# A graph attention layer on one core: the layer norm moved behind the projection, and four steps of masks and the fc1 split made during it

## Chip, core and metric

The kernel runs on one core of a Trainium2 chip. The metric is the device time of one execution in microseconds, the median of the runs shown; less is better.

## What is computed

One graph attention layer on 8192 nodes of 512 features, with a dense 8192 x 8192 adjacency matrix, and an MLP behind it (sizes are those of the arrays given):

```python
h = _layernorm(x, ln1_g, ln1_b)            # x: 8192 x 512
Wh = h @ W                                 # 8192 x 64
f_src = Wh @ a[:F_OUT, 0]
f_dst = Wh @ a[F_OUT:, 0]
e = f_src[:, None] + f_dst[None, :]
e = jnp.where(e >= 0, e, ALPHA * e)
att = jax.nn.softmax(jnp.where(adj > 0, e, MASK_VAL), axis=1)
h_prime = att @ Wh
x = x + h_prime @ fc_w.T + fc_b
h2 = _layernorm(x, ln2_g, ln2_b)
m = jax.nn.gelu(h2 @ fc1_w.T + fc1_b, approximate=False)
return x + m @ fc2_w.T + fc2_b
```

## The kernel before

Work is ordered by hand: each engine has its own instruction stream, and semaphores join them. TensorE is called PE, its weight loads PEld, VectorE DVE, ScalarE ACT, GpSimd POOL; SyncE (SP) issues all DMAs.

Stage 1 goes over 16 groups of 512 rows (`NB`). SP loads a group of x into one of four buffers `xin` (1 MB). DVE takes mean and variance (`group_stats`, `group_variance`), POOL the power -1/2, and DVE normalises the rows in place (`group_rows`). PE transposes them in 128 x 128 pieces into four banks (`transpose_group`, line 783), ACT writes them out with gain and bias of the norm (L431, tile `ht`, one buffer), and PE multiplies with W (`project`, line 797), where two more columns of W hold W times the two halves of a, so that f_src and f_dst come out as columns 64 and 65. Each quarter of `project(g)` is followed by a quarter of the transposes of group g+1. ACT copies the product to `wh_all` and `sd` (`keep`).

Then come the handover and the attention. The softmax splits into a positive and a negative branch of the leaky ReLU: an edge is in one or the other by the sign of f_src + f_dst, and in each branch the exponential is a product of a row and a column factor. So each branch needs a 0/1 mask (of a step: two tiles of 128 source columns by 512 destination rows, 32 steps a block, 16 blocks) and weights `wpos`, `wneg`: Wh times the column factor, split in a rounded high part (ACT, `high_weights`, L456) and the rest (DVE, `low_weights`, L598). The full products before the split are `full_pos` and `full_neg`; DVE makes the first of four pieces (L574), POOL the others. The handover holds the maximum of f_dst, four exponentials, the first piece and the splitting of the denominators' weights into three bf16 terms (L583, L589). PE also sums Wh over all nodes there, with 128 instructions of one column (line 824); the mean serves in the projection fc.

For a step k DVE compares scores with a threshold (`sign`, L663, two instructions) and multiplies with the adjacency tile (`mask_sign`, L673); ACT makes the two masks from that (`mask_pair`, L462 and L463, four buffers); PE multiplies (`attention`, lines 837, 838) and, every second step, adds the denominators (line 847). SP keeps four adjacency tiles of 512 KB in flight. During block 0 the other pieces of the weights are split (`WEIGHTS_AT`), fc1 and fc2 are loaded through one staging area `stage` one after the other (`STAGE1_AT`, `STAGE2_AT`) and split by DVE, fc2 by POOL too (`prepare`), and PE multiplies fc1 with the second norm's bias by one-column instructions (line 927, steps 10 to 17). From step 33 on the previous block is evacuated, normalised and goes through the MLP, by tables of step numbers that the change leaves alone.

## Time and profile before

| | us |
|---|---|
| median of 3 runs (1751.87 to 1757.49) | 1752.34 |
| profiled execution | 1752.89 |
| its span, first to last instruction | 1751.1 |
| PE busy | 1662.7 (95%) |
| DVE busy | 1528.4 (87%) |
| ACT busy | 1326.7 (76%) |
| POOL busy | 347.9 (20%) |

A time row below starts with its start in us from the first instruction, then its duration in us, the engine and the line; in brackets stands how long the engine had been idle before, and what ended that. Busy shares are means over stages with different limits, so the stretches are read one by one.

### The profile page before, as it was taken

To read this page: it belongs to the slowest core of one execution; us is meant where nothing else is said; L and a number is where in the kernel's file an instruction comes from. 1 tells how busy PE (TensorE), PEld (TensorE's weight loads), DVE (VectorE), ACT (ScalarE), POOL (GpSimd) and SP (SyncE) were. 2 spreads that over 40 slices of the span, in tenths; PEclk is the share of its full clock that TensorE was granted. 3 is DMA by queue.
4 is the path that set the end of the run, shared out by engine and by line. 5 is a ranking of instruction groups with operands and counts; after the bars stand their busy time and mean duration, and the time that the engine had idled before them with its cause. 6 is when DMAs were issued, how large, how long until landed. Compare 5 with 4: busy or idle time off the path is not lost.

```text
span 1751.1 us, 27849 instructions
## 1 busy us (share of the span) xinstructions
PE 1662.7 (95%) x10350; PEld 1252.2 (72%) x10382; DVE 1528.4 (87%) x2375; ACT 1326.7 (76%) x1778; POOL 347.9 (20%) x350
## 2 busy tenths in 40 slices
PE   6977778999999999999999999999999999999998
PEld 5974435777777777777777777777777777777787
DVE  7869899998989999999999899999999998989822
ACT  3546588888888888888888888888888888888732
POOL 1130101222222121222221222221211222222222
PEclk9976589999999999999999999999999999999999
DMA  5515566565665666565656566566666565666410
GB/s 203 195 56 202 196 219 217 196 199 193 193 213 193 211 193 219 196 211 192 213 180 209 187 207 212 194 208 198 210 203 210 193 202 189 195 210 193 145 49 25
DMA packets 90977, 329.49 MB, mean 188 GB/s; under 512 B 11157, under 2 KB 11349, under 8 KB 88794
## 3 DMA queue, kind: packets, MB, share of 16 engines
q1 hardware_dynamic: 90842, 327.71, 56.5%
q8 instruction: 82, 1.34, 0.3%
q14 instruction: 53, 0.43, 0.1%
HBM read 310.86 MB, written 16.81 MB: 187 GB/s over the span
## 4 chain that ended last, share of the span: by engine, by line
PE 89%; DVE 6%; issue 2%; DMA 1%; ACT 1%; SPq 0%; DVEq 0%; POOLq 0%; POOL 0%; ACTq 0%; PEldq 0%
PE bank L915 22%; PE bank L899 21%; PE bank L837 13%; PE bank L838 13%; PE bank L847 8%; PE bank L797 3%; PE bank L880 3%; DVE arena L673 2%; PE bank L888 2%; PE bank L783 1%; PE bank L861 1%; DVE arena L663 1%; PE bank L910 1%; DMA arena<-in_fc_wt 1%; DMA arena<-in_adj_tiles 1%
## 5 line engine op out<-in xcount | busy, mean ns | idle before, releaser
L462 ACT ACTIVATE mpos<-arena 128x1024 fp32r<-128x1024 bf16 x512 | 543.0, 1061 | 286.2 <-PE bank L847 181.2
L673 DVE SCALAR_TENSOR_TENSOR arena<-arena 128x1024 bf16<-128x1024 int32 x512 | 694.1, 1356 | 22.9 <-DVE arena L685 7.1
L663 DVE TENSOR_SCALAR arena<-arena,negd 128x512 bf16<-128x512 f32 x1024 | 485.3, 515 | 74.6 <-ACT mneg L463 70.6
L463 ACT ACTIVATE mneg<-arena 128x1024 fp32r<-128x1024 bf16 x512 | 535.8, 1047 | 0.0
L837 PE MATMUL bank<-mpos,wpos 128*128 128x512 f32 x1024 | 456.6, 446 | 43.7 <-ACT mneg L463 25.2
L838 PE MATMUL bank<-mneg,wneg 128*128 128x512 f32 x1024 | 413.9, 404 | 0.0
L402 POOL TENSOR_TENSOR m_lo<-arena,m_hi 128x256 fp32r<-128x256 f32 x256 | 222.3, 868 | 900.2 <-ACT m_hi L481 899.2
L837 PEld LDWEIGHTS bank<-mpos,wpos 128*128 128x128 f32 x1024 | 199.6, 195 | 119.0 <-issue 38.4
L838 PEld LDWEIGHTS bank<-mneg,wneg 128*128 128x128 f32 x1024 | 200.7, 196 | 44.9 <-issue 14.4
L915 PE MATMUL bank<-fc_hi,m_hi 128*128 128x512 f32 x512 | 227.6, 445 | 3.0 <-PE bank L847 2.5
L915 PE MATMUL bank<-fc_lo,m_hi 128*128 128x512 f32 x512 | 201.5, 394 | 0.0
L915 PE MATMUL bank<-fc_hi,m_lo 128*128 128x512 f32 x512 | 201.3, 393 | 0.0
L899 PEld LDWEIGHTS bank<-h_hi,fc_hi 128*128 128x128 f32 x1024 | 153.7, 189 | 33.7 <-issue 7.4
L915 PEld LDWEIGHTS bank<-fc_hi,m_hi 128*128 128x128 f32 x512 | 95.9, 187 | 100.7 <-issue 82.4
L899 PE MATMUL bank<-h_hi,fc_hi 128*128 128x256 f32 x1024 | 166.2, 284 | 0.9 <-PE bank L915 0.9
L899 PE MATMUL bank<-h_lo,fc_hi 128*128 128x256 f32 x1024 | 164.4, 283 | 0.0
L899 PE MATMUL bank<-h_hi,fc_lo 128*128 128x256 f32 x1024 | 164.1, 283 | 0.0
L847 PE MATMUL bank<-mneg,den_neg 128*3 128x512 bf16 x1024 | 162.2, 396 | 0.0
L847 PE MATMUL bank<-mpos,den_pos 128*3 128x512 bf16 x1024 | 162.1, 396 | 0.0
L479 ACT ACTIVATE arena<-bank,fc_bias 128x256 f32<-128x256 f32 x256 | 117.9, 460 | 55.4 <-PE bank L915 41.5
L397 POOL TENSOR_TENSOR rstd<-var_eps,minus_half 128x1 f32<-128x1 f32 x64 | 93.2, 1456 | 319.0 <-DVE var_eps L726 319.0
L899 PEld LDWEIGHTS bank<-h_lo,fc_hi 128*128 128x128 f32 x1024 | 140.9, 191 | 0.0
(112 smaller groups left out, 1590.7 us busy)
## 6 DMA issues: line engine op xcount, KB each, us to landing
arena<-in_adj_tiles SPq DMA_DIRECT2D x512, 512.0 KB, 3.5
xin<-in_x SPq DMA_DIRECT2D x16, 1024.0 KB, 4.9
arena<-in_x SPq DMA_DIRECT2D x32, 512.0 KB, 5.7
out<-arena SPq DMA_DIRECT2D x32, 512.0 KB, 5.5
arena<-s_dram SPq DMA_DIRECT2D x16, 256.0 KB, 4.7
arena<-in_fc_wt SPq DMA_DIRECT2D x2, 2048.0 KB, 9.4
arena<-in_w SPq DMA_DIRECT2D x1, 128.0 KB
arena<-in_w_t SPq DMA_DIRECT2D x1, 128.0 KB
```

The lines of the kernel that those rows point to most:

```text
L397: pool.tensor_tensor(rstd[:, t:t + 1], var_eps[:, t:t + 1], minus_half[:, t:t + 1], ALU.pow).then_inc(rstd2, 1)
L402: pool.tensor_tensor(m_lo[:, h % 2, :], gl[:, h % 2, :], m_hi[:, h % 2, :].bitcast(F32), ALU.subtract).then_inc(m_made, 1)
L462: act.activation(mpos[:, k % RM, :], src, ACT.Relu, scale=2.0).then_inc(masks, 1)
L463: act.activation(mneg[:, k % RM, :], src, ACT.Relu, scale=-2.0).then_inc(masks, 1)
L479: act.activation(gl[:, h % 2, :], ps_f[h % 2][:, 0:SUB], ACT.Gelu, bias=fc1_bias[:, h:h + 1])
L663: ins = dve.tensor_scalar(sign_ring[:, k % RS, u * BLK:(u + 1) * BLK], s_bc[:, ib % 2, :], negd[:, j:j + 1], 0.5, ALU.is_ge, ALU.subtract)
L673: dve.scalar_tensor_tensor(out=sign_ring[:, k % RS, :], in0=adj_ring[:, k % RA, :], scalar=0.0, in1=sign_ring[:, k % RS, :], op0=ALU.is_gt ...
L837: pe.matmul(ps_pos[:, :], wpos[:, j, :], mpos[:, r, cut], start=(j == 0), stop=(j == NT - 1))
L838: pe.matmul(ps_neg[:, :], wneg[:, j, :], mneg[:, r, cut], start=(j == 0), stop=(j == NT - 1))
L847: ins = pe.matmul(ps_den[o:o + 3, :], dw[:, j, :], half, start=(p == 0), stop=(p == NQ - 1), tile_position=(0, o))
L899: ins = pe.matmul(ps_f[h % 2][:, 0:SUB], wt[:, k, cut], v[:, k, :], start=(i == 0), stop=(i == 3 * KT - 1))
L915: ins = pe.matmul(ps_y[t][:, :], m[:, h % 2, cut], wt[:, h, :], start=False, stop=(h == HT - 1 and i == 2))
```

## The change

W is loaded first, with six small loads that ACT issues. DVE scales W's rows with the norm's gain and bias, PE sums the columns (a product with ones), and DVE subtracts the column means: `wc`. PE now transposes raw x, ACT copies it (two buffers `ht`), and PE multiplies it with `wc`, which removes the row mean; DVE then multiplies each product row with the reciprocal deviation and adds the bias row (`group_rows`, four instructions on 66 columns that read PSUM), straight into `wh_all`. The statistics are still taken from x, but nothing of the transposes waits for them. All 16 transposes of group g+1 stand ahead of the product of group g.

Inside the stage stand now also: the load of fc1, its high halves on ACT (`FC1_HI_AT`) and low halves on DVE (`FC1_LO_AT`), the scores of the first 512 rows (by way of DRAM, as before) and the masks of steps 0 to 3 (`EARLY_AT`). The weights come in five pieces, the first of 8 tiles of 64, all made by DVE (`full_weights`). The sum of Wh stands in steps 2 to 9 (`MEAN_AT`). fc2 has a buffer of its own, is loaded at step 8 and split in steps 36 to 41 by ACT and DVE. POOL keeps the powers and the MLP's part.

The core of the diff:

```diff
-WEIGHTS_AT = (0, 1, 3, 5)
-STAGE1_AT = 10
-FC1_PREP_AT = 10
+
+EARLY = 4
+FC1_RAW_AFTER = 5
+ADJ_AFTER = 6
+S0_AT = 2
+NEGD0_AT = 2
+FC1_HI_AT = (5, 7, 9, 11)
+FC1_LO_AT = (6, 8, 10, 12)
+EARLY_AT = (7, 9, 11, 13)
+
+FULL_AT = (4, 6, 9, 12)
+LOW_AT = (5, 8, 11, 14)
+MEAN_AT = 2
 BIAS_MM_AT = 10
+FC2_RAW_AT = 8
+MEAN_COL_AT = 14
 ROW3_AT = 14
 BIAS3_AT = 16
-STAGE2_AT = 21
-FC2_PREP_AT = 22
-MEAN_ROW_AT = 8
-FCW_AT = 14
+MEAN_ROW_AT = 17
+FCW_AT = 20
+FC1_BIAS_AT = 22
+FC2_HI_AT = (36, 37, 38, 39)
+FC2_LO_AT = (38, 39, 40, 41)
...
-            for k in range(RA):
-                load_adj(k)
+            for g in range(NB):
+                if g >= RX:
+                    sp.wait_ge(xin_read, g + 1 - RX)
+                    sp.wait_ge(xin_free, g + 1 - RX)
+                sp.dma_start(xin[g % RX], x[g]).then_inc(xin_in[g % RX], 16)
+                if g == FC1_RAW_AFTER:
+                    sp.dma_start(fc1_raw, fc1_wt.rearrange("(k p) n -> p k n", p=P)).then_inc(fc1_in, 16)
+                if g == ADJ_AFTER - 1:
+                    sp.wait_ge(s0_sb, 1)
+                    sp.dma_start(s_dram[0, 0:BLK].rearrange("(t p) -> t p", p=P), s0_rows).then_inc(s0_out, 16)
+                if g == ADJ_AFTER:
+                    sp.wait_ge(s0_out, 16)
+                    sp.dma_start(s_bc[:, 0, :], s_dram[0:1, 0:BLK].broadcast_to([P, BLK])).then_inc(s_in[0], 16)
+                if ADJ_AFTER <= g < ADJ_AFTER + EARLY:
+                    load_adj(g - ADJ_AFTER)
+
...
-                if k == STAGE1_AT:
-                    sp.wait_ge(weights_made, NT // WT)
+                if k == FC2_RAW_AT:
+                    sp.dma_start(fc2_raw, fc2_wt.rearrange("(k p) n -> p k n", p=P)).then_inc(fc2_in, 16)
+                if k == ROW3_AT:
+                    sp.wait_ge(weights_made, len(CHUNKS))
                     sp.wait_ge(mean_ps, 1)
-                    sp.dma_start(stage1, fc1_wt.rearrange("(k p) n -> p k n", p=P)).then_inc(stage1_in, 16)
-                if k == STAGE2_AT:
-                    sp.wait_ge(stage1_read, 1)
-                    sp.wait_ge(bias_mm, 1)
-                    sp.dma_start(stage2, fc2_wt.rearrange("(k p) n -> p k n", p=P)).then_inc(stage2_in, 16)
...
-
-            pool.wait_ge(wh_sb, 2 * NB + 4)
-            pool.wait_ge(exps_set, 2)
-            for p in range(1, NT // WT):
-                for c in range(2):
-                    tiles = slice(p * WT, (p + 1) * WT)
-                    pool.tensor_tensor(full[c][:, tiles, :], wh_all[:, tiles, :],
-                                       bd[:, c, tiles].unsqueeze(2).broadcast_to([P, WT, F]), ALU.mult
-                                       ).then_inc(full_made, 1)
-
-
-            pool.wait_ge(prep_chain, KT + 1)
-            pool.tensor_tensor(fc2_lo[:, 0:HT // 2, :], stage2[:, 0:HT // 2, :],
-                               fc2_hi[:, 0:HT // 2, :].bitcast(F32), ALU.subtract).then_inc(stage2_read, 1)
...
+            for dst, src in ((w_rows, w_t), (a2[:, :], a), (ident[:, :], ident_in),
+                             (wsb[:, :, 0:F], w.rearrange("(k p) n -> p k n", p=P)),
+                             (g1[:, :], ln1_g), (b1[:, :], ln1_b)):
+                act.dma_start(dst, src).then_inc(first_in, 16)
+            for dst, src in ((g2[:, :], ln2_g), (b2[:, :], ln2_b), (fc1b[:, :], fc1_b),
+                             (fcw[0:F, :], fc_wt), (fcw[F:F + 2, :], fc_b.broadcast_to([2, D]))):
+                act.dma_start(dst, src).then_inc(consts_in, 16)
...
+            for g in range(NB):
+                for k in range(KT):
+                    act.wait_ge(xt1, g * KT + (k + 1))
+                    if g >= 2 and k == 0:
+                        act.wait_ge(wh_ps, g - 1)
+                    act.copy(ht[g % 2][k], ps_t[k][:, :]).then_inc(h1, 1)
+                if g == S0_AT + 1:
+                    act.wait_ge(s0_ps, 1)
+                    act.copy(s0_rows, ps_misc[0:TB, 0:P]).then_inc(s0_sb, 1)
+                if g in FC1_HI_AT:
+                    k = FC1_HI_AT.index(g)
+                    act.wait_ge(fc1_in, 16)
+                    act.wait_ge(consts_in, 16 * CONSTS)
+                    act.activation(fc1_hi[:, k, :], fc1_raw[:, k, :], ACT.Copy, scale=g2[:, k:k + 1]
+                                   ).then_inc(fc1_hi_made, 1)
+                if g - 2 in EARLY_AT:
+                    mask_pair(EARLY_AT.index(g - 2))
...
+            high_weights(0)
+            act.wait_ge(s_ps, 1)
+            act.copy(s_rows, ps_s[0:NT, 0:P]).then_inc(s_sb, 1)
...
+            for k in range(EARLY, LAST):
                 if k < STEPS:
                     mask_pair(k)
+                if k in FULL_AT:
+                    high_weights(FULL_AT.index(k) + 1)
+                if k in FC2_HI_AT:
+                    i = FC2_HI_AT.index(k)
+                    act.wait_ge(fc2_in, 16)
+                    act.wait_ge(bias_mm, 1)
+                    act.copy(fc2_hi[:, 2 * i:2 * i + 2, :], fc2_raw[:, 2 * i:2 * i + 2, :]).then_inc(fc2_hi_made, 1)
...
                 dve.wait_ge(rstd1, g + 2)
+                dve.wait_ge(wh_ps, g + 1)
                 for t in range(TB):
-                    ins = dve.tensor_scalar(xin[par][:, t, :], xin[par][:, t, :], mv_2[:, par % 2, t, 0:1],
-                                            rstd_2[:, par % 2, t:t + 1], ALU.subtract, ALU.mult)
-                ins.then_inc(xn1, 1)
-
-
-            group_stats(0, 0, 0)
-            group_variance(0, 0)
+                    ins = dve.scalar_tensor_tensor(out=wh_all[:, g * TB + t, :],
+                                                   in0=ps_wh[g % 2][:, t * FE:(t + 1) * FE],
+                                                   scalar=rstd_2[:, g % 2, t:t + 1], in1=bw_bc,
+                                                   op0=ALU.mult, op1=ALU.add)
+                ins.then_inc(wh_sb, 1)
...
+            def full_weights(p):
+
+                a0, a1 = CHUNKS[p]
+                for c in range(2):
+                    dve.tensor_tensor(full[c][:, 0:a1 - a0, :], wh[:, a0:a1, :],
+                                      bd[:, c, a0:a1].unsqueeze(2).broadcast_to([P, a1 - a0, F]), ALU.mult
+                                      ).then_inc(full_made, 1)
...
+            for k in range(KT):
+                dve.tensor_scalar(wgb[:, k, 0:FE], wsb[:, k, :], g1[:, k:k + 1], None, ALU.mult)
+                ins = dve.tensor_scalar(wgb[:, k, FE:2 * FE], wsb[:, k, :], b1[:, k:k + 1], None, ALU.mult)
+            ins.then_inc(scaled, 1)
+            dve.wait_ge(colsum_ps, 1)
+            dve.tensor_copy(bw_bc, ps_misc[:, FE:2 * FE]).then_inc(wc_made, 1)
+            dve.scalar_tensor_tensor(out=wc, in0=ps_misc[:, 0:FE].unsqueeze(1).broadcast_to([P, KT, FE]),
+                                     scalar=-1.0 / D, in1=wgb[:, :, 0:FE], op0=ALU.mult, op1=ALU.add
+                                     ).then_inc(wc_made, 1)
...
+            group_variance(0)
...
+                    group_variance(g + 1)
+                group_rows(g)
+                if g == NEGD0_AT:
+                    dve.wait_ge(wh_sb, NEGD0_AT)
+                    dve.tensor_scalar(negd[:, 0:2 * EARLY], d_col[:, 0:2 * EARLY], -1.0, None, ALU.mult
+                                      ).then_inc(split_chain, 1)
+                if g in FC1_LO_AT:
+                    k = FC1_LO_AT.index(g)
+                    dve.wait_ge(fc1_hi_made, k + 1)
+                    dve.scalar_tensor_tensor(out=fc1_lo[:, k, :], in0=fc1_raw[:, k, :], scalar=g2[:, k:k + 1],
+                                             in1=fc1_hi[:, k, :].bitcast(F32), op0=ALU.mult, op1=ALU.subtract
+                                             ).then_inc(fc1_made, 1)
+                if g in EARLY_AT:
+                    k = EARLY_AT.index(g)
+                    dve.wait_ge(split_chain, 1)
+                    sign(k)
+                    mask_sign(k)
...
+            full_weights(0)
+            low_weights(0)
...
+            dve.sem_inc(den_made, 1)
...
+            sign(EARLY)
+            for k in range(EARLY, LAST):
                 if k < STEPS:
                     mask_sign(k)
                     if k + 1 < STEPS:
                         sign(k + 1)
-                if k < NQ:
-                    if k in WEIGHTS_AT:
-                        low_weights(WEIGHTS_AT.index(k))
-                    prepare(k)
+                if k in FULL_AT:
+                    full_weights(FULL_AT.index(k) + 1)
+                if k in LOW_AT:
+                    low_weights(LOW_AT.index(k) + 1)
+                prepare(k)
...
+            def transpose_group(g):
+                pe.wait_ge(xin_in[g % RX], g // RX * 16 + 16)
+                for k in range(KT):
+                    if g > 0:
+                        pe.wait_ge(h1, (g - 1) * KT + (k + 1))
+                    for t in range(TB):
+                        ins = pe.transpose(ps_t[k][:, t * P:(t + 1) * P], xin[g % RX][:, t, k * P:(k + 1) * P],
+                                           ident[:, :])
+                    ins.then_inc(xt1, 1)
+                pe.wait_ge(xt1, g * KT + KT)
+                pe.sem_inc(xin_free, 1)
+
+            def project(g):
+
+                if g >= 2:
+                    pe.wait_ge(wh_sb, g - 1)
...
-                    if k == KT - 1:
-                        ins.then_inc(wh_ps, 1)
-                    if not (isinstance(g, int) and g == NB - 1):
-                        transpose_group(g + 1, (par + 1) % RX, k)
-
+                ins.then_inc(wh_ps, 1)
...
+            transpose_group(0)
...
+                ins = pe.matmul(ps_misc[:, 0:2 * FE], ones, wgb[:, k, :], start=(k == 0), stop=(k == KT - 1))
+            ins.then_inc(colsum_ps, 1)
+            pe.wait_ge(wc_made, 2)
             for g in range(NB):
...
+                if g < NB - 1:
+                    transpose_group(g + 1)
+                project(g)
...
-            for t in range(NT):
-                ins = pe.matmul(ps_wh[0][0:F, 0:1], wh_all[:, t, :], ones[:, 0:1], start=(t == 0), stop=(t == NT - 1))
-            ins.then_inc(mean_ps, 1)
...
+                    if ib == 0 and q < DQ:
+                        pe.wait_ge(den_made, 1)
...
+                if MEAN_AT <= k < MEAN_AT + HT:
+                    i = k - MEAN_AT
+                    for t in range(i * HT, (i + 1) * HT):
+                        ins = pe.matmul(ps_wh[0][0:F, 0:1], wh[:, t, :], ones[:, 0:1],
+                                        start=(t == 0), stop=(t == NT - 1))
+                    if i == HT - 1:
+                        ins.then_inc(mean_ps, 1)
```

On PE at the start of stage 1 (`ident` marks transposes, `128x66` the products, `arena` and `w_early` are shared memory). Before:

```order
L783 MATMUL bank<-ident,xin 128x128 x16
L797 MATMUL bank<-arena 128x66 x4
L783 MATMUL bank<-ident,xin 128x128 x4
L797 MATMUL bank<-arena 128x66 x4
L783 MATMUL bank<-ident,xin 128x128 x4
```

and now:

```order
L811 MATMUL bank<-ident,xin 128x128 x16
L839 MATMUL bank<-w_early,arena 128x132 x4
L811 MATMUL bank<-ident,xin 128x128 x16
L825 MATMUL bank<-w_early,ht 128x66 x16
L811 MATMUL bank<-ident,xin 128x128 x16
L825 MATMUL bank<-w_early 128x66 x16
```

The transposes stood in fours between quarters of a product; now all of the next group stand ahead of the whole product, and the column sums (`128x132`) between the first two groups' transposes.

On DVE at the handover, from the first full weights to the first mask made behind them (`arena<-arena,negd` is a step's threshold). Before:

```order
L574 TENSOR_TENSOR full_pos<-arena 128x1024
L574 TENSOR_TENSOR full_neg<-arena 128x1024
L583 CAST den_pos<-arena 128x64
L583 CAST den_neg<-arena 128x64
...
L583 CAST den_pos<-arena 128x64
L583 CAST den_neg<-arena 128x64
L663 TENSOR_SCALAR arena<-arena,negd 128x512 x2
L673 SCALAR_TENSOR_TENSOR arena<-arena 128x1024
L663 TENSOR_SCALAR arena<-arena,negd 128x512 x2
L598 TENSOR_TENSOR wpos<-full_pos,wpos 128x16x64
L598 TENSOR_TENSOR wneg<-full_neg,wneg 128x16x64
```

and now:

```order
L580 TENSOR_TENSOR full_pos<-arena,exps 128x512
L580 TENSOR_TENSOR full_neg<-arena,exps 128x512
L641 TENSOR_TENSOR wpos<-full_pos,wpos 128x8x64
L641 TENSOR_TENSOR wneg<-full_neg,wneg 128x8x64
L654 CAST den_pos<-exps 128x64
...
L654 CAST den_neg<-exps 128x64
L562 TENSOR_SCALAR arena<-arena,negd 128x512 x2
L572 SCALAR_TENSOR_TENSOR arena<-arena 128x1024
L562 TENSOR_SCALAR arena<-arena,negd 128x512 x2
L580 TENSOR_TENSOR full_pos<-arena,exps 128x512
L580 TENSOR_TENSOR full_neg<-arena,exps 128x512
```

The first piece is half as long and its low part (`wpos`, `wneg`) moved ahead of the denominators; the first masks behind it are those of step 4, with the second piece's full products between them.

On PE around the sum of Wh (`64x1`, one column each) and the first steps of block 0. Before, at the end of the handover:

```order
L822 MATMUL bank<-dmax,arena 128x1
L824 MATMUL bank<-arena 64x1 x64
L837 MATMUL bank<-mpos,wpos 128x512
L838 MATMUL bank<-mneg,wneg 128x512
L837 MATMUL bank<-mpos,wpos 128x512
L838 MATMUL bank<-mneg,wneg 128x512
```

and now, from the denominators of steps 0 and 1 on:

```order
L880 MATMUL bank<-mpos,den_pos 3x512 x2
L880 MATMUL bank<-mneg,den_neg 3x512 x2
L880 MATMUL bank<-mpos,den_pos 3x512 x2
L880 MATMUL bank<-mneg,den_neg 3x512 x2
L970 MATMUL bank<-arena 64x1 x8
L868 MATMUL bank<-mpos,wpos 128x512
L869 MATMUL bank<-mneg,wneg 128x512
L868 MATMUL bank<-mpos,wpos 128x512
L869 MATMUL bank<-mneg,wneg 128x512
L970 MATMUL bank<-arena 64x1 x8
```

The sum's 64 products stood ahead of the first attention matmul; eight of them now stand ahead of each of steps 2 to 9.

## Rows read from the trace of the kernel before

**Rows 1.** Windows: length; PE, PEld, DVE, ACT, POOL; granted clock; DMA share; GB/s.

```profile
10.00:15.00 5.00, 0.45 (x3) 0.36 (x2) 2.61 (x5) 1.45 (x2) 1.23 (x2) 1.00 1.01 419
...
35.00:112.00 77.00, 71.70 (x638) 68.52 (x637) 52.13 (x148) 43.49 (x81) 11.07 (x11) 1.00 0.45 157
...
116.00:120.00 4.00, 4.00 (x39) 4.00 (x40) 3.97 (x4) 1.04 (x1) 4.00 (x3) 0.50 0.02 4
...
180.00:190.00 10.00, 10.00 (x47) 7.50 (x40) 9.55 (x19) 4.01 (x4) 0.00 (x0) 0.50 0.35 111
...
200.00:300.00 100.00, 70.35 (x361) 41.51 (x359) 90.79 (x130) 73.34 (x82) 10.66 (x6) 0.81 0.66 222
...
400.00:800.00 400.00, 396.27 (x2454) 295.21 (x2454) 369.98 (x555) 328.38 (x435) 85.71 (x85) 1.00 0.61 200
```

**Rows 2.** Timeline of PE and PEld: projection (L797) and transposes (L783).

```profile
26.54 1.08 PE L797 MATMUL bank<-arena 128*128 128x66 f32 x8 [0.30 <-ACT arena L424]
...
101.65 0.97 PEld L797 LDWEIGHTS bank<-arena 128*128 128x128 f32 x8
...
102.49 0.48 PEld L783 LDWEIGHTS bank<-ident,xin 128*128 128x128 f32 x4
...
102.94 0.97 PEld L797 LDWEIGHTS bank<-arena 128*128 128x128 f32 x8
...
106.08 3.76 PE L797 MATMUL bank<-arena 128*128 128x66 f32 x32 [0.31 <-ACT arena L424]
```

**Rows 3.** Timeline of the handover, DVE and PE.

```profile
110.34 0.22 DVE L560 TENSOR_REDUCE dmax<-arena 128x1 f32<-128x64 f32 x1 [14.54 <-ACT arena L424]
...
113.28 1.22 DVE L574 TENSOR_TENSOR full_pos<-arena 128x1024 f32<-128x1024 f32 x1 [0.47 <-ACT arena L444]
...
117.27 1.92 DVE L583 CAST den_pos<-arena 128x64 bf16<-128x64 f32 x1
...
127.21 0.22 DVE L583 CAST den_neg<-arena 128x64 bf16<-128x64 f32 x1
...
132.87 0.76 PE L837 MATMUL bank<-mpos,wpos 128*128 128x512 f32 x1 [8.14 <-DVEq L601]
```

**Rows 4.** Timeline of DVE: masks (L673), weight split (L598), bias split, one of 512 columns.

```profile
131.45 1.22 DVE L598 TENSOR_TENSOR wneg<-full_neg,wneg 128x1024 fp32r<-128x1024 f32 x1
...
144.19 1.23 DVE L673 SCALAR_TENSOR_TENSOR arena<-arena 128x1024 bf16<-128x1024 int32 x1 [0.21 <-DVE wneg L598]
...
183.22 0.17 DVE L639 MEMSET arena<- 128x128 bf16 x1
...
188.78 1.23 DVE L673 SCALAR_TENSOR_TENSOR arena<-arena 128x1024 bf16<-128x1024 int32 x1 [0.22 <-DVE arena L651]
...
221.28 1.22 DVE L673 SCALAR_TENSOR_TENSOR arena<-arena 128x1024 bf16<-128x1024 int32 x1
...
234.04 1.23 DVE L673 SCALAR_TENSOR_TENSOR arena<-arena 128x1024 bf16<-128x1024 int32 x1
...
279.31 0.68 DVE L737 TENSOR_TENSOR h_lo<-bank,h_hi 128x512 fp32r<-128x512 f32 x1
```

**Rows 5.** Timeline of the start, DVE and PE.

```profile
5.66 2.47 DVE L526 BATCH_NORM_STATS2 stats<-xin 128x6 f32<-128x512 f32 x4 [4.80 <-DMA xin<-in_x]
...
8.58 1.86 PE L806 MATMUL bank<-a,arena 64*128 64x2 f32 x8 [8.58 <-DMA fcw<-in_fc_b]
...
8.69 0.17 DVE L539 TENSOR_SCALAR var_eps<-mv 128x4 f32<-128x4 f32 x1
...
16.73 3.68 PE L783 MATMUL bank<-ident,xin 128*128 128x128 f32 x16 [6.29 <-DVE xin L544]
```

**Rows 6.** Timeline of PE: steps of block 0 with one-column work (L927).

```profile
182.15 0.77 PE L837 MATMUL bank<-mpos,wpos 128*128 128x512 f32 x1
...
184.00 1.70 PE L927 MATMUL bank<-b,arena 128*128 128x1 f32 x8
...
190.23 0.77 PE L837 MATMUL bank<-mpos,wpos 128*128 128x512 f32 x1
```

310 lines of the change are left out of this document (126 added, 184 removed).

## Prediction

> **What bounds the kernel now.** I read the busy time by stretches first, then the timeline of three places: the start, one group of the projection, and the steps of block 0. From 400 us on TensorE (PE) is busy 396 of 400 us at full granted clock, and nothing that the change touches lies there; between 200 and 300 it is busy 70 of 100 at a granted clock of 0.81, with VectorE (DVE) at 91 [rows 1]. So whatever is gained must come from before about 290 us, where PE takes over, and a gain there passes one for one to the end, because what follows is the same instruction stream.
>
> Three stages lie there. *Stage 1* (layer norm, transposes, projection) is bound by PE. From the start of group 1's projection to that of group 15's are 79.54 us, 5.68 for each of 14 groups; the row that opens a group has waited 0.30 for ScalarE's (ACT's) copy of the product, the visible part of the 0.5 between this 5.68 and the 5.16 of PE's own work (below) [rows 2]. The *handover* runs from the last projection matmul, 106.08 + 3.76 = 109.84, to the first attention matmul at 132.87: 23.0 us [rows 2, 3]. *Block 0* is bound by DVE: from the mask of step 4 at 144.19 to that of step 32 at 234.04 are 89.85 us, where 28 steps at the undisturbed pace, 12.76 us for six, would be 59.5 [rows 4]. The difference is weight splitting and other preparation that stands between the masks on DVE.
>
> **The change, part by part.** I place each part on the clock of the profiled run (1752.89 us, 0.55 above the median).
>
> *Start.* Before, group 0 is normalised ahead of its transposes, which begin at 16.73 [rows 5]. Now PE waits only for x and for six small loads issued from ACT, then runs the small product (1.86), transposes raw x (3.68, the slow price of the first sixteen), eight instructions for the column sums at 0.23 each (1.8, from that same row of 1.86 for eight), waits for two DVE operations (0.8 with semaphores, an estimate), transposes group 1 (16 at 0.11, 1.8) and projects group 0 (3.7): 13.7 us after the six loads have landed. The trace of before has one queue, so their landing is bounded from both sides: 6 us, if they go through as promptly as x's first group, which was read at 5.66, and 15 us, if they end only behind the four groups of x that the other queue issues at once (4.2 MB at the 419 GB/s seen between 10 and 15 us is 10 us, behind some 3 us of issue and latency, with the small pieces on top) [rows 1, 5]. I take 12, nearer the late end, as the same DMA engines serve both. Group 0 is then projected at 25.7; before, the same point is 26.54 [rows 2]. So this part gains only 0.8, with ends of +6.8 and -2.2.
>
> The Trainium skill, "DMA: Bandwidth & Descriptors", section "Queues, rings and completion order", says that each DMA engine alternates between the queues that have work, a packet of several descriptors at a time. By that rule the small loads would trade packets with x almost to its end, about 14 us, and the whole would come out 2 us later than I say; no trace here has two queues to show it.
>
> *Projection.* The transposes of a group now stand together ahead of its predecessor's product, h is double buffered, and the wait at each group's start falls. What is late next is PE's own work. Interleaved as before, eight product instructions take 0.84 and four transposes 0.45 (101.65 to 102.49 to 102.94), so four such pieces are 5.16; the last group, uninterrupted, took 3.76 for its 32, which with 1.8 for transposes is 5.56 [rows 2]. I take 5.3, since that 3.76 holds a start of its own. DVE must stay below: statistics 3.2 a group (5.66 to the end of the row at 8.69) [rows 5], four row updates on 66 columns at 0.2 (between 0.22 for 64 columns and 0.68 for 512 [rows 3, 4]), so 4.0, or 64 for 16 groups; and moved in, four fc1 low halves at 1.2 and four early masks at 2.12, 13.3 in all [rows 4]. That is 77 us beside PE's 85; in groups 6 to 13 DVE needs 5.7 against 5.3, and the two product banks cover the 3 us that it falls behind. If an update cost 0.68, DVE would need 108 and this cover would be gone. ACT's fc1 copies and early masks fit behind four copies a group. SyncE's queue now waits for the first scores' round trip ahead of x's groups 6 and 7, which are needed three groups later, and 2 MB of fc1 and 2 MB of adjacency go in the same stretch; 21 MB over 95 us is 220 GB/s against the 419 seen. Stage 1 ends at 25.7 + 14 x 5.3 + 3.7 = 103.6, from 101.6 to 107.2 by this term, against 109.84: 6.2 us gained with the start.
>
> *Handover.* Four steps of masks are ready by then. Left are the four last row updates and the reduction's start (1.05), the chain to the first full weights (110.34 to 113.28, 2.9), and an eighth of the weights only: two operations at 0.68, then the split behind ACT's copies, 2.8. PE starts 7 us after stage 1 instead of 23. GpSimd's six weight products are gone; beside them DVE's small denominators took 1.92, alone 0.22 [rows 3], so twelve of these now take 2 and not 10. With step 4's threshold (0.9) and a late adjacency tile (its load waits on SyncE behind the scores; I allow 0.8) the mask of step 4 starts 10.5 after stage 1, at 114.1, where it was 144.19. This is the largest term, 30.1 with the 6.2.
>
> *Block 0.* 28 steps at 2.12 are 59.5. All full products of later chunks are now DVE's own: chunk 1 is four operations at 0.68, chunks 2 to 4 twelve at 1.2, 17.1 in all; the fc2 bias split stays at 5.6 (183.22 to 188.78); three small ones are 1.0 [rows 4]. The sum is 83.2 against 89.85: fc1's splits, fc2's and the wait for the fc2 load go, the weights of the other chunks come. The 2 MB fc2 load is now at step 8, where weight work lengthens the steps, so I charge nothing; 4 us if that cover fails. PE may add to this: the 128 one-column matmuls of the mean, 0.1 each, now stand in steps 2 to 9 and the bias ones in 10 to 17. In before, PE was at half clock in both (0.50 from 116 to 120 and from 180 to 190, though busy throughout), while 200 to 300 has 0.81 [rows 1]. Two steps with one-column work took 8.08 there, of which twice 1.7 were that work, so 4.7 without it [rows 6]. At half clock PE is done with step 17 at 7 + 4.7 + 16 x 4.04 = 76 us after stage 1, and mask 21, wanted at 71, has to wait for it, as four pairs of masks are buffered. I add 4 (ends 0 and 13). The mask of step 32 then starts at 114.1 + 83.2 + 4 = 201.3.
>
> *Block 1.* fc2's split now stands at steps 36 to 41: four DVE operations at 1.2, 4.8 that nothing hides, since DVE is still the bound there (ends 3 and 6, as ACT also copies four times).
>
> **Sum.** 234.04 - 201.3 - 4.8 = 27.9 us; 1752.9 - 27.9 = 1725.0 for the profiled run, 1724.5 against the median.
>
> **The rivals.** *Everything prompt:* the small loads land at 6, a group takes 5.16, PE never holds the masks. 6 + 2 + 4 = 12 us more: 1712.5. For it speaks that x is in flight anyway; against it that 12 loads share the engines.
> *Half clock through block 0:* the one-column work keeps the clock down and PE, not DVE, ends the block, at 7 + 4.7 + 64.6 + 33 = 109 us after stage 1, where masks alone would let it end at about 96. That is 13, of which 4 are in the forecast: 1733.5. The window from 180 to 190 speaks for it; the four ready steps, which let PE start with wide matmuls, against.
> *Half clock in stage 1, the other side:* sixteen transposes and then a long run of narrow products, where before the two alternated, might not hold the granted clock. At the price of the first sixteen transposes, 3.68 instead of 1.8, everything in a group doubles: 14.7 groups at 4.5 more are 66 us, 1790.5. It passes the old time once more than 6 of the groups run so. Against it: the granted clock was 1.00 over all of 35 to 112, past the last group's 3.76 us of nothing but products [rows 1, 2].
>
> **How the numbers follow.** Forecast 0.60, all prompt 0.17, half clock in block 0 0.17, half clock in stage 1 0.05, anything else 0.01. The range goes from 1708 to 1738: from just under the prompt case to the half-clock case with the loads landing at 15 (3 more) and the late end of block 1 (1 more). A measurement here tells about 0.3% (5 us) from no change. All but the last cases are faster by more than that: 0.94; slower 0.05; same 0.01.
>
> **What would show it.** Right: first transposes at about 14; the last projection matmul near 104; the first attention matmul 7 us later; denominators of about 0.2; mask 32 at about 201; from 400 us on rows as before. Wrong: DVE updates nearer 0.7 than 0.2, a granted clock under 1 in stage 1, or DVE waiting for adjacency between steps 9 and 13. If stage 1 and the handover come out as said and the total does not, block 0's PE term is at fault.

## The result, and the profile after the change

| | before | changed |
|---|---|---|
| median, us | 1754.91 (4 runs, 1751.87 to 1759.76) | 1735.93 (4 runs, 1734.01 to 1739.99) |
| profiled execution, us | 1752.89 | 1734.43 |
| its span, us | 1751.1 | 1732.6 |
| its mean granted clock | 0.968 | 0.982 |

(A fourth run of the kernel before, of 1759.76, has moved its median from 1752.34.) The ratio of the medians is 0.9911, with a 95% interval from 0.9893 to 0.9929: the change is faster by 0.9%, about 19 us. I had forecast 1724.5, a gain of 1.6%. The time lies within the range of 1708 to 1738, but the forecast was 11 us too low. In the profiled runs 18.5 us were gained where the sum said 27.9.

Timeline of TensorE (PE) in the changed kernel, as in [rows 2, 3, 5]: start, length, engine, line, operation, count, and in brackets the idle time and what is inferred to have ended it.

```profile
15.93 1.86 PE L832 MATMUL bank<-a,w_early 64*128 64x2 f32 x8 [15.93 <-DMA b<-in_ln_b]
17.73 3.67 PE L811 MATMUL bank<-ident,xin 128*128 128x128 f32 x16
21.71 1.95 PE L839 MATMUL bank<-w_early,arena 128*128 128x132 f32 x8 [0.31 <-PE bank L811]
...
26.44 3.76 PE L825 MATMUL bank<-w_early,ht 128*128 128x66 f32 x32
...
99.75 1.92 PE L811 MATMUL bank<-ident,xin 128*128 128x128 f32 x16
101.98 3.76 PE L825 MATMUL bank<-w_early 128*128 128x66 f32 x32 [0.30 <-ACT ht L436]
...
107.88 3.76 PE L825 MATMUL bank<-w_early,ht 128*128 128x66 f32 x32 [0.40 <-ACT w_early L436]
111.48 3.74 PE L825 MATMUL bank<-w_early 128*128 128x66 f32 x32
...
122.11 0.76 PE L868 MATMUL bank<-mpos,wpos 128*128 128x512 f32 x1 [4.23 <-DVEq L644]
```

Read it from the top. PE stands still until 15.93, when the last of the small loads has landed (forecast 12), so group 0's product ends at 30.2 (forecast 25.7). From there to 107.88 the products start every 81.44 / 14 = 5.82 us, where I had 5.3 and the kernel before had 5.68. Each product still has 0.3 to 0.4 of idle time ahead of it. Stage 1 ends at 111.48 + 3.74 = 115.22: later than before (109.84), where it was to be 6.2 earlier. The first attention matmul follows 6.9 after that, as forecast (7).

VectorE (DVE) in the changed kernel, timeline of the handover and the blocks, as in [rows 3, 4]:

```profile
115.32 0.86 DVE L548 SCALAR_TENSOR_TENSOR arena<-bank,rstd,w_early 128x66 f32<-128x66 f32 x4 [2.67 <-PE bank L825]
...
122.05 0.22 DVE L654 CAST den_pos<-exps 128x64 bf16<-128x64 f32 x1
...
123.66 0.22 DVE L654 CAST den_neg<-exps 128x64 bf16<-128x64 f32 x1
...
125.35 1.22 DVE L572 SCALAR_TENSOR_TENSOR arena<-arena 128x1024 bf16<-128x1024 int32 x1 [0.44 <-DMA arena<-in_adj_tiles]
...
168.43 1.23 DVE L572 SCALAR_TENSOR_TENSOR arena<-arena 128x1024 bf16<-128x1024 int32 x1 [3.86 <-DMA arena<-in_adj_tiles]
...
210.58 1.23 DVE L572 SCALAR_TENSOR_TENSOR arena<-arena 128x1024 bf16<-128x1024 int32 x1
...
228.06 1.22 DVE L678 TENSOR_TENSOR fc_lo<-fc_raw,fc_hi 128x1024 fp32r<-128x1024 f32 x1
```

Four row updates take 0.86 (0.2 each, as forecast), the denominator operations 1.8 (ten of them; I had counted twelve), the mask of step 4 starts at 125.35 and that of step 32 at 210.58. Only one mask in between waits long: at step 15, 3.86 us, for its adjacency tile. The first of fc2's four low-half products stands at 228.06.

Windows of the changed kernel, with the columns of [rows 1], for stage 1, for the 60 us behind the mask of step 4, and for a steady part:

```profile
35.00:112.00 77.00, 72.96 (x638) 70.24 (x638) 62.23 (x188) 38.99 (x66) 12.59 (x14) 1.00 0.52 191
125.00:185.00 60.00, 54.73 (x334) 36.95 (x333) 54.28 (x77) 38.54 (x40) 0.00 (x0) 0.70 0.54 191
400.00:800.00 400.00, 395.76 (x2458) 295.21 (x2458) 368.86 (x552) 329.48 (x439) 83.86 (x83) 1.00 0.61 201
```

The granted clock is 1.00 throughout stage 1, and from 400 us on nothing has moved. In the profiled execution of each kernel below that has the change, 1521.6 to 1523.4 us lie between the start of mask 32 and the end of the span, so what a kernel gains or loses is made up before that mask:

| step of the sum | forecast, us | measured, us |
|---|---|---|
| group 0 projected at | 25.7 | 30.2 |
| from there to the end of stage 1 | 77.9 | 85.0 |
| end of stage 1 to mask 4 | 10.5 | 10.1 |
| mask 4 to mask 32 | 87.2 | 85.2 |
| given back behind mask 32 | 4.8 | 5.0 |

(The last row: mask 32 is 23.46 earlier than before, the span 18.5 shorter.) Stage 1 missed by 11.6; the other three made it 9.4 in all. The experiments ask what holds PE ahead of each product, what holds the small loads, and what sets block 0's pace.

### The profile page after: what moved, and what is told of

The parts are those of the page before. It is cut to its first block, busy times and chain, and to the rows that moved or that the text cites. A ratio compares the mean times of both kernels' runs of the same rounds, so it can differ in the third digit from the quotient of the medians.

```text
span 1732.6 us, 27925 instructions
## 1 busy us (share of the span) xinstructions
PE 1653.5 (95%) x10359; PEld 1246.7 (72%) x10391; DVE 1505.2 (87%) x2394; ACT 1313.7 (76%) x1756; POOL 328.0 (19%) x343
## 4 chain that ended last, share of the span: by engine, by line
PE 89%; DVE 6%; issue 2%; ACT 2%; DMA 1%; ACTq 0%; DVEq 0%; POOLq 0%; POOL 0%; SPq 0%; PEldq 0%
PE bank L951 22%; PE bank L934 21%; PE bank L868 13%; PE bank L869 13%; PE bank L880 8%; PE bank L825 3%; PE bank L913 3%; DVE arena L572 2%; PE bank L921 2%; DVE arena L562 2%; PE bank L894 1%; PE bank L811 1%; PE bank L946 1%; DMA b<-in_ln_b 1%; ACT w_early L436 1%
## 5 line engine op out<-in xcount | busy, mean ns | idle before, releaser
L868 PE MATMUL bank<-mpos,wpos 128*128 128x512 f32 x1024 | 452.2, 442 | 27.3 <-ACT mneg L429 12.5
L869 PE MATMUL bank<-mneg,wneg 128*128 128x512 f32 x1024 | 409.8, 400 | 0.0
## 6 DMA issues: line engine op xcount, KB each, us to landing
fc_raw<-in_fc_wt SPq DMA_DIRECT2D x2, 2048.0 KB, 10.5
w_early<-in_w ACTq DMA_DIRECT2D x1, 128.0 KB, 12.5
```

What stands on the lines that cost most here:

```text
L868: pe.matmul(ps_pos[:, :], wpos[:, j, :], mpos[:, r, cut], start=(j == 0), stop=(j == NT - 1))
L869: pe.matmul(ps_neg[:, :], wneg[:, j, :], mneg[:, r, cut], start=(j == 0), stop=(j == NT - 1))
```

## The experiments

Medians of different runs are compared by their ratio to the kernel before, which ran beside each of them on the same chip. "Mask 4 to 32" is read from DVE's timeline, in the profiled execution of each kernel. Kernels "without the sum of Wh" (e5, e10, e11, e14) leave most of the mean of Wh out and so don't compute the layer; they show only what that work costs.

| kernel | median, us | ratio to before | 95% interval | mask 4 to 32, us |
|---|---|---|---|---|
| changed kernel | 1735.93 | 0.9911 | 0.9893 to 0.9929 | 85.2 |
| e1 no drain | 1726.65 | 0.9841 | 0.9793 to 0.9889 | 85.1 |
| e2 interleaved | 1735.66 | 0.9888 | 0.9840 to 0.9937 | 89.0 |
| e8 interleaved, no drain | 1727.42 | 0.9844 | 0.9796 to 0.9893 | 88.4 |
| e6 before, no drain | 1742.37 | 0.9930 | 0.9906 to 0.9954 | 88.7 |
| e3 small loads first | 1726.11 | 0.9837 | 0.9781 to 0.9893 | 84.7 |
| e4 fc2's row later | 1735.54 | 0.9891 | 0.9865 to 0.9918 | 83.3 |
| e5 no sum of Wh | 1734.07 | 0.9879 | 0.9857 to 0.9901 | 85.5 |
| e11 both of these | 1732.73 | 0.9882 | 0.9848 to 0.9915 | 86.7 |
| e10 is e8, no sum of Wh | 1724.47 | 0.9833 | 0.9802 to 0.9863 | 84.9 |
| e9 is e1 + e3 + e4 | 1722.46 | 0.9804 | 0.9775 to 0.9834 | 96.7 |
| e15 is e1 + e3 | 1717.95 | 0.9806 | 0.9786 to 0.9825 | 85.7 |
| e12 is e9, PE filled | 1719.76 | 0.9805 | 0.9773 to 0.9837 | 88.2 |
| e13 is e9, sum of Wh earlier | 1720.90 | 0.9814 | 0.9797 to 0.9832 | 87.6 |
| e14 is e9, no sum of Wh | 1717.64 | 0.9799 | 0.9780 to 0.9819 | 86.7 |
| e7 before, GpSimd held | 1752.77 | 0.9994 | 0.9974 to 1.0014 | 88.3 |

### What holds TensorE ahead of each product

After its sixteen transposes PE waits for their own completion, to tell SyncE that x's buffer is free. That is the suspect ("drain"). In e1 SyncE waits for the transposes' semaphore by itself and PE doesn't wait:

```diff
-                    sp.wait_ge(xin_free, g + 1 - RX)
+                    sp.wait_ge(xt1, (g + 1 - RX) * KT)
...
-                pe.wait_ge(xt1, g * KT + KT)
-                pe.sem_inc(xin_free, 1)
```

> The changed kernel without TensorE's wait for its own transposes at each group's end; SyncE waits for the transposes' own semaphore before it loads x two groups on, and nothing else is moved. Theory A (the idle 0.51 us ahead of each group's products is TensorE draining its own transposes): the products' period in stage 1 falls from 5.815 to about 5.3 us, stage 1 ends 7 us earlier (115.2 to about 108) and the time falls by about 7. Rival B (the idle time is ScalarE's copy of the product before, or comes with every change from transposes to products): the period stays at 5.8 and the time moves by under 1 us.

e6 makes the same edit in the kernel before:

> The kernel before, with the same wait of TensorE for its own transposes taken out and SyncE waiting for the transposes' own semaphore; nothing of the change is in it. Theory A (the wait at each group's start of the kernel before, which the prediction put down to ScalarE's copy of the product, is that wait): the groups' period in stage 1 falls from 5.68 to about 5.16 us, stage 1 ends about 8 us earlier, the time falls by 7 to 8. Rival B (ScalarE's copy ends it, as the prediction read it): the period stays at 5.6 to 5.7 us and the time within 1 us.

e2 puts the transposes of the next group back between the quarters of the product, as before, with the drain kept:

```diff
-                ins.then_inc(wh_ps, 1)
+                    if k == KT - 1:
+                        ins.then_inc(wh_ps, 1)
+                    if g < NB - 1:
+                        transpose_group(g + 1, k)
```

> The changed kernel with the order of the kernel before in stage 1: a quarter of the next group's transposes behind each quarter of this group's product, the wait for the transposes kept at the group's end. Theory A (the interleaving hid part of the weight loads, the wait is the same in both orders): a period of about 5.5 to 5.7 us in place of 5.815, stage 1 shorter by 2 to 4 us, the time down by as much. Rival B (the order on TensorE is worth nothing, the product's own length sets the period): the period stays at 5.8, the time within 1 us.

And e8 is both edits:

> Both edits at once: the interleaved order and no wait of TensorE for its own transposes. Theory A (they are two separate costs): the period falls to about 5.16 us, the interleaved quarters of the kernel before without the gap at each group's start, stage 1 ends about 10 us earlier and the time falls by about 10. Rival B (the two edits remove the same idle time): no more than the better of the two alone, about 7 us. Rival C (VectorE's copies of the transposes or ScalarE's of the product become the limit): the period stays above 5.5.

PE's timeline in e1, the first product and the end of stage 1:

```profile
24.40 3.69 PE L823 MATMUL bank<-w_early,ht 128*128 128x66 f32 x32
...
96.60 1.92 PE L811 MATMUL bank<-ident,xin 128*128 128x128 f32 x16
98.35 3.69 PE L823 MATMUL bank<-w_early,ht 128*128 128x66 f32 x32
101.87 3.74 PE L823 MATMUL bank<-w_early 128*128 128x66 f32 x32
```

In e6, the kernel before without the drain (the last full group and the last product):

```profile
92.11 1.00 PE L794 MATMUL bank<-arena 128*128 128x66 f32 x8
92.95 0.61 PE L783 MATMUL bank<-ident,xin 128*128 128x128 f32 x4
...
96.80 0.60 PE L783 MATMUL bank<-ident,xin 128*128 128x128 f32 x4
97.24 3.69 PE L794 MATMUL bank<-arena 128*128 128x66 f32 x32
```

and ScalarE's copy there, of the line that the brackets of the kernel before name:

```profile
97.27 0.17 ACT L424 COPY arena<-bank 128x8 f32<-128x8 f32 x1
```

The bracketed waits are gone. In e1 the products start 5.28 apart ((98.35 - 24.40) / 14, its first being at 24.40) instead of 5.82; in e6 5.13 (97.24 - 92.11) instead of 5.68, and DVE's first handover operation comes at 101.44 instead of 110.34. (In e1 2.0 us more come from the start, ahead of the first product.) ScalarE's copies, which the brackets named, are unchanged, and in e6 the last product starts at 97.24, before the named copy has even begun, so PE doesn't need it. Rival B falls in both kernels: the 0.54 us a group were PE waiting for its own transposes to complete. The bracket named an event that came at about the same time. It also understated the cost: it showed 0.30, but without the wait the product starts 0.17 before the transposes' end as the profile has it (98.35 against 96.60 + 1.92) and its row is 0.07 shorter, 3.69 against 3.76. e8's period of 5.13 is theory A's, two separate costs. (Its rival C swaps two engines: ScalarE copies the transposes, VectorE scales the products.) The two orders differ by 0.15: with the drain 5.67 in e2 (108.28 less 102.61) against 5.82, without it 5.13 in e8 against 5.28. The theory's "2 to 4 us" for e2 comes out in stage 1 (its first attention matmul is at 119.14 against 122.11), but not in the time: e2 and e8 take 3 to 4 us longer from mask 4 to mask 32, and end no earlier than the changed kernel and e1. Where that goes is the third question.

### What holds the small loads

e3 lets SyncE load x of group 0 and then wait for the first six small loads before it loads group 1:

```diff
+                if g == 1:
+                    sp.wait_ge(first_in, 16 * FIRST)
                 sp.dma_start(xin[g % RX], x[g]).then_inc(xin_in[g % RX], 16)
```

> The changed kernel with one wait more at the start: SyncE loads x of group 0, then waits until the first small loads have landed before it loads x of group 1. Theory A (the six small loads share the DMA engines with the 1 MB of x of group 1 and so land at 15.93): they land at 6 to 9 us, the first product comes some 7 us earlier, stage 1 and the time lose about 7 us. Rival B (the small loads are slow by their own many small packets, whatever runs beside them): they still land after 12, and the time falls by under 3 us. A third outcome: x of group 1 lands so late that TensorE waits for it, which would give part of the gain back.

DMA issues of the first 20 us, with their size and the time from issue to landing, in the changed kernel:

```profile
xin<-in_x SPq DMA_DIRECT2D x4, 1024.0 KB, 9.1
w_early<-in_w ACTq DMA_DIRECT2D x1, 128.0 KB, 12.5
```

and in e3:

```profile
w_early<-in_w ACTq DMA_DIRECT2D x1, 128.0 KB, 4.6
```

with PE's start there:

```profile
8.00 1.87 PE L834 MATMUL bank<-a,w_early 64*128 64x2 f32 x8 [8.00 <-DMA b<-in_ln_b]
...
17.91 3.76 PE L827 MATMUL bank<-w_early,ht 128*128 128x66 f32 x32 [0.15 <-PE bank L813]
...
103.00 3.74 PE L827 MATMUL bank<-w_early 128*128 128x66 f32 x32
```

The weight that took 12.5 us to land takes 4.6, PE begins at 8.00 instead of 15.93, the first product at 17.91 instead of 26.44, and stage 1 ends 8.5 earlier; no product waits for x. Theory A holds, rival B falls: the small loads are not slow by themselves, they share the engines with three groups of x that nobody needs yet. The span is 9.3 us shorter (1723.3). The Trainium skill, "DMA: Bandwidth & Descriptors", section "Queues, rings and completion order", says that a DMA engine takes turns between the queues that have work, a packet at a time. That the loads land with x, and early without it, agrees; the 14 that I estimated from it was 2 us too early, my own 12 was 4.

### What sets block 0's pace

The one long wait, at step 15, has its cause in SyncE's queue of the changed kernel (the columns of a timeline):

```profile
164.36 0.26 SPq L359 DMA_DIRECT2D arena<-in_fc_b  x1
164.67 19.27 SPq L329 DMA_DIRECT2D arena<-in_adj_tiles  x9
```

The first of these, fc2's row, waits on SyncE until DVE has made the last low part of the weights (step 14), and the adjacency tile of step 15 stands behind it. fc2's 2 MB of weights, which I had named as the risk, were issued 37 us earlier. e4 moves the row:

```diff
-ROW3_AT = 14
-BIAS3_AT = 16
+ROW3_AT = 19
+BIAS3_AT = 21
```

> The changed kernel with fc2's row of rounding sums asked for at step 19 instead of 14 and used at step 21 instead of 16, nothing else. Theory A (SyncE's queue is held at that row until fc2's low halves are made on VectorE, and the adjacency tile behind it comes late for that): the one stall of 3.86 us ahead of a mask at step 15 goes, masks 4 to 32 take about 81.3 us instead of 85.2, the time falls by about 4. Rival B (the 2 MB of fc2's weights at step 8 press the adjacency tiles): the stall stays where it is, 3 to 4 us, and the time within 1 us. Rival C (the stall covers TensorE at half clock): the stall goes and waits for ScalarE's copies of TensorE's results take its place, the time within 1 us.

DVE's waits over 0.9 us between masks 4 and 32 in e4, and those two masks:

```profile
125.73 1.23 DVE L572 SCALAR_TENSOR_TENSOR arena<-arena 128x1024 bf16<-128x1024 int32 x1 [0.31 <-DMA arena<-in_adj_tiles]
...
175.65 0.88 DVE L562 TENSOR_SCALAR arena<-arena,negd 128x512 bf16<-128x512 f32 x2 [1.06 <-ACT mneg L429]
...
181.47 0.88 DVE L562 TENSOR_SCALAR arena<-arena,negd 128x512 bf16<-128x512 f32 x2 [0.91 <-ACT mneg L429]
...
209.05 1.22 DVE L572 SCALAR_TENSOR_TENSOR arena<-arena 128x1024 bf16<-128x1024 int32 x1
```

and what ScalarE itself waited for, ahead of the second of these waits:

```profile
179.43 1.06 ACT L428 ACTIVATE mpos<-arena 128x1024 fp32r<-128x1024 bf16 x1 [1.92 <-PE bank L880]
```

The stall is gone, so it was the row (rival B falls). But half of it comes back as waits for ScalarE (`mneg`), which waits for PE to free a pair of masks, and mask 32 is only 1.9 us sooner after mask 4; the time doesn't move. That is rival C: behind the late tile stood PE.

e5 takes work from PE instead:

```diff
-                    for t in range(i * HT, (i + 1) * HT):
+                    for t in ([0] if i == 0 else [NT - 1] if i == HT - 1 else []):
```

> The changed kernel with TensorE's sum of Wh in block 0 cut from its 64 tiles to the first and the last, so that most of the mean of Wh is left out; the work before and behind it stays. It takes some 9 us of TensorE's work out of block 0. Theory A (in block 0 TensorE at half clock has slack, VectorE's masks and the one late adjacency tile set the pace): masks 4 to 32 still take 84 to 85.5 us, the stall of 3.9 us at step 15 stays, the time moves by under 1 us. Rival B (the prediction's term: TensorE at half clock costs some 4 us in block 0): masks 4 to 32 take 81 us or less, the time falls by about 4.

```profile
168.77 1.23 DVE L572 SCALAR_TENSOR_TENSOR arena<-arena 128x1024 bf16<-128x1024 int32 x1 [4.10 <-DMA arena<-in_adj_tiles]
```

The stall stays (4.10 us), mask 4 to 32 takes 85.5, the time is the changed kernel's within the intervals: theory A. So neither edit alone gives anything. Both together:

> The changed kernel with fc2's row of rounding sums at steps 19 and 21 and with TensorE's sum of Wh in block 0 cut to the first and the last tile, so that most of the mean of Wh is left out. Each alone moved the time by under 2 us. Theory A (the late adjacency tile and TensorE at half clock are two bounds of the same length in block 0, each hiding the other): together they give the 4 us that neither gave alone, masks 4 to 32 in 81 to 82 us, the time about 1731.5. Rival B (neither is a bound, VectorE's own work fills block 0): masks 4 to 32 at 84 to 85 us, the time 1734 to 1736.

This run is inconclusive: 1732.73, its runs from 1729.71 to 1737.03. In the profiled one the block takes 86.7, and DVE waits 2.06 us for PE's product of the mean's row (L976) and then 3.13 for `mneg`. Between 160 and 180 us PE is at a granted clock of 0.50 there, and between 148 and 186 the 64 one-column matmuls of fc1's bias sum take 11.4 us. So PE at half clock could hold block 0 even without the sum of Wh; my theory, that the sum was the half of PE's work that mattered, isn't borne out by this kernel. In e2 and e8 PE had begun to hold the masks: in e2 it is busy for all 60.00 us from 122 on, at a granted clock of 0.56 (the changed kernel: 54.73 at 0.70), and DVE waits 3.13 for `mneg` beside its 3.58 for the tile. On e8 the same cut was tried:

> The interleaved order without TensorE's wait for its own transposes (1727.42 us), with TensorE's sum of Wh in block 0 cut to the first and the last tile, so that most of the mean of Wh is left out. Theory A (that kernel lost the 2 us that its shorter stage 1 should have given, and 1 more, to TensorE at half clock in block 0: waits of 1.84 and 1.50 us on ScalarE's copies): those waits go and the time falls to about 1724. Rival B (they are lost elsewhere): 1727 as before.

The waits for `mneg` of 1.84 and 1.50 us are gone, the block takes 84.9 instead of 88.4, and the median is 1724.47 against 1727.42, its runs within 1.3 us of each other. That agrees with theory A, and answers where the shorter stage 1 of e2 and e8 went; but the gain in time isn't shown, as the two intervals overlap.

### All together, and a clock that decides

e9 takes the edits of e1, e3 and e4 together:

> Three edits together on the changed kernel: no wait of TensorE for its own transposes, x of group 1 held until the small loads have landed, fc2's row of rounding sums at steps 19 and 21. Theory A (three separate costs on the path): about 9 and 9.5 us from the two that were measured alone and 4 from the third, 22 us below the changed kernel, about 1713 us, 0.978 of the kernel before. Rival B (the earlier stage 1 ends, the more TensorE at half clock sets block 0's pace): TensorE's half clock takes back the 4 us of the third edit, about 1717 us.

The median is 1722.46, but the six runs go from 1712.50 to 1729.63, in the order of their mean granted clock: 0.984, 0.979, 0.975, 0.975, 0.974, 0.971. The profiled one is the slowest. Its windows of the handover and of the next 60 us, about from mask 4 (108.90) on:

```profile
98.00:105.00 7.00, 1.45 (x9) 0.99 (x8) 5.25 (x19) 2.22 (x8) 0.58 (x1) 0.70 0.00 0
...
108.00:168.00 60.00, 60.00 (x296) 42.59 (x298) 48.32 (x65) 34.36 (x36) 0.00 (x0) 0.50 0.56 194
```

The second of these windows in e15, which is this kernel without e4's edit (mask 4 at 107.95):

```profile
108.00:168.00 60.00, 60.00 (x324) 41.77 (x323) 54.24 (x77) 38.19 (x40) 0.00 (x0) 0.59 0.53 190
```

In e9 PE is at half clock (0.50, the lower of its levels, 1.2 GHz) for all of the 60 us, busy throughout, and DVE, which had 54 us of work in such a stretch of the other kernels, gets to 48. Three of DVE's six long waits for `mneg`, which make 14.9 us in all:

```profile
162.84 0.88 DVE L564 TENSOR_SCALAR arena<-arena,negd 128x512 bf16<-128x512 f32 x2 [3.52 <-ACT mneg L431]
...
170.93 0.88 DVE L564 TENSOR_SCALAR arena<-arena,negd 128x512 bf16<-128x512 f32 x2 [3.89 <-ACT mneg L431]
...
178.01 0.88 DVE L564 TENSOR_SCALAR arena<-arena,negd 128x512 bf16<-128x512 f32 x2 [2.17 <-ACT mneg L431]
```

This is the forecast's second rival, half clock through block 0, at about its price: 96.7 us from mask 4 to 32, 13.5 more than the 83.2 that I had summed up for DVE alone (the rival's price was 13). Only this slowest run has a trace; that the others differ from it by block 0's clock is read from their mean clocks. Theory A's 1713 is the fastest of the runs; four of the other five lie above rival B's 1717. The window ahead of it shows how it begins: PE is busy 1.45 of the 7 us from 98 to 105, in the handover, and the clock falls to 0.50 before 103; in the changed kernel it falls in the same place (0.50 from 120 to 124) but is back at 1.00 by 126. e12 fills that handover with transposes:

```diff
+            for i in range(10):
+                pe.transpose(ps_wa[:, 0:P], ident[:, :], ident[:, :])
             pe.wait_ge(dmax_part, 1)
...
+            for i in range(30):
+                pe.transpose(ps_wa[:, 0:P], ident[:, :], ident[:, :])
```

> The kernel of the three edits together (median 1722.46 us, its runs from 1712.50 at a mean granted clock of 0.984 to 1729.63 at 0.971) with TensorE kept at work between stage 1 and block 0: 10 transposes of the identity into a bank that nobody reads, ahead of its wait for the largest row sum, and 30 more ahead of the first attention matmul, where it waited 4.23 us. Theory A (TensorE loses its clock in those idle stretches, and block 0 then runs with TensorE at its limit): the granted clock is 1.00 between stage 1's end and block 0's first tens of us, the waits of 1.5 to 3.9 us on ScalarE's copies in block 0 go, the time is about 1712 with a spread of under 6 us. Rival B (the clock falls inside block 0 anyway): the time stays at about 1722 with the same spread. Rival C (the added transposes delay the first attention matmul): 1 to 4 us slower than 1722.

Windows of e12, the handover and then block 0:

```profile
98.00:105.00 7.00, 5.37 (x45) 4.67 (x44) 5.64 (x19) 3.02 (x8) 0.00 (x0) 1.00 0.01 3
105.00:110.00 5.00, 5.00 (x44) 3.46 (x43) 4.34 (x15) 1.30 (x3) 0.00 (x0) 1.00 0.86 306
110.00:120.00 10.00, 8.79 (x67) 6.05 (x70) 9.79 (x15) 8.32 (x10) 0.00 (x0) 0.77 0.99 362
120.00:130.00 10.00, 10.00 (x71) 6.87 (x64) 9.73 (x13) 7.23 (x8) 0.00 (x0) 0.55 0.61 225
```

The filling does what it was for (1.00 through the handover and past the first attention matmul, which isn't late: 104.83 against 105.61), but the clock falls 10 us later, inside block 0. The time, 1713.57 to 1725.94, is e9's by its interval. So rival B: the handover's idle time isn't what decides, as far as these runs can tell. e13 moves part of the sum of Wh into the handover (`mean_tiles(a, b)` is the same matmul for tiles a to b):

```diff
+            pe.wait_ge(wh_sb, NB - 1)
+            mean_tiles(0, 8)
             pe.wait_ge(dmax_part, 1)
...
+            mean_tiles(8, 40)
...
-                if MEAN_AT <= k < MEAN_AT + HT:
+                if MEAN_AT + 5 <= k < MEAN_AT + HT:
```

> The kernel of three edits, with 40 of the 64 tiles of TensorE's sum of Wh moved out of block 0's first five steps of it into TensorE's idle time between stage 1 and block 0: 8 ahead of its wait for the largest row sum, 32 ahead of the first attention matmul, where it waited 4.23 us; nothing is left out. At half clock a step's 8 tiles take 1.87 us, so some 9 us of TensorE's work leave block 0. Theory A (these matmuls at half clock set block 0's pace): the waits of 1.5 to 3.9 us on ScalarE's copies shrink, masks 4 to 32 in about 85 us instead of 96.7 of the profiled run, a median of about 1715 us with less spread than 17. Rival B (the half clock and the pace come from the matmuls of fc1's bias sum at steps 10 to 17): 1720 to 1722 with the same spread. Rival C (the tiles delay the first attention matmul by 1 to 4 us): no better than 1722.

e14 cuts the sum as e5 does:

> The kernel of three edits, with TensorE's sum of Wh in block 0 cut to the first and the last tile, so that most of the mean of Wh is left out: how much of its spread of 17 us is that sum at half clock. Theory A: masks 4 to 32 in 82 to 86 us, a median of about 1713 us, a spread under 6. Rival B (the bias sum and the attention matmuls at half clock are enough): a median of 1718 to 1722 with a spread over 10.

Moving 40 tiles of the sum into the handover (e13) puts the first attention matmul 13.5 us behind the last product (108.66 less 95.21), where e9 had 10.9, so the delay of rival C came, if not its time, and the median is 1720.90; leaving the sum out (e14) gives 1717.64, short of theory A's 1713, with 86.7 from mask 4 to 32. The spread is narrower in both, 4.5 and 5.9 us, over five and four runs. Neither is told apart from e9 by the intervals.

And e15 is e9 with fc2's row back at steps 14 and 16:

> The kernel of three edits without the third: TensorE's wait for its own transposes out and x of group 1 held until the small loads have landed, fc2's row of rounding sums at steps 14 and 16 as in the changed kernel. Theory A (behind the adjacency tile that comes late at step 15 stands TensorE at half clock, so the third edit gives nothing): within 3 us of the three edits' 1722.46. Rival B (the third edit is worth its 4 us): 1726 or more. Rival C (the third edit costs, since an even pace of masks leaves TensorE's clock low): 1717 to 1719, the sum of the two edits measured alone.

1717.95, from 1716.00 to 1722.28: e4's edit gives nothing here either. Rival B falls. Rival C's number came, but by the ratio to the kernel before e15 (0.9806) and e9 (0.9804) are alike, as theory A has it, so a cost of the third edit isn't shown. With two edits of a few lines, e15 beats both kernels: 0.9806 of the kernel before, where the change alone has 0.9911. In its profiled run the mask of step 4 starts at 107.95, 17.4 earlier than in the changed kernel, and the span is 16.6 shorter.

### GpSimd beside VectorE

e7 is the kernel before with one wait more on GpSimd, ahead of its first product of the weights:

```diff
+            pool.wait_ge(split_chain, 13)
```

> The kernel before with GpSimd held back from its products of the weights until VectorE has split the denominators; nothing of the change is in it. Theory A (the denominators' 12 small operations take 10 us there because GpSimd's large products run beside them): they take about 2 us, the first mask of the full steps comes 6 to 8 us earlier, and the time falls by as much, less what the later products cost. Rival B (the small operations are slow for another reason): they still take 8 to 10 us and the time is the same or up to 5 us worse.

DVE's timeline in e7, from the denominators on:

```profile
118.60 0.22 DVE L584 CAST den_pos<-arena 128x64 bf16<-128x64 f32 x1
...
120.46 2.53 DVE L664 TENSOR_SCALAR arena<-arena,negd 128x512 bf16<-128x512 f32 x2
123.02 2.80 DVE L674 SCALAR_TENSOR_TENSOR arena<-arena 128x1024 bf16<-128x1024 int32 x1
125.75 4.16 DVE L664 TENSOR_SCALAR arena<-arena,negd 128x512 bf16<-128x512 f32 x2
129.83 2.92 DVE L599 TENSOR_TENSOR wpos<-full_pos,wpos 128x1024 fp32r<-128x1024 f32 x1
```

With GpSimd's products held back the ten denominator operations take 1.8 us instead of 10 ([rows 3]: 1.92 for one of them there), so the forecast had their cause right. But from 120.6, when GpSimd starts, the threshold of 0.88 takes 2.5 to 4.2, the mask of 1.23 takes 2.80, the product of 1.22 2.92. The mask of step 4 comes 33.7 us after DVE's first handover operation (147.11 less 113.38), where it was 33.85 (144.19 less 110.34). The whole gain is given back in the next operations: the time is the same. The Trainium skill, "GPSIMD Engine Reference", section "1. Specifications", says that GpSimd shares its SBUF interfaces with VectorE, with contention for VectorE's instructions in a two-port mode or with two SBUF inputs. The trace agrees that VectorE slows beside GpSimd, by 2 to 9 times on these operations (1.92 against 0.22 for a cast). In the kernel before the slowed casts and subtractions take 1.78 to 1.97, about as long as one of the GpSimd products beside them (1.89 to 1.95). The changed kernel has no such products on GpSimd at all, and there both the denominators (1.8) and the mask behind them (1.22) are short; that it gains here by taking them away, and wouldn't by moving them, is what e7 and these rows together suggest.

## Why the forecast was wrong, step by step

**Projection: the step that failed.** I wrote that "the wait at each group's start falls", since the row said that it ended with ScalarE's copy, and h's second buffer would take that away. The wait was PE's for its own transposes, it was in the kernel before too (e6), and the change keeps it. PE's own work I had nearly right: 5.3 against the 5.28 of e1, and 5.16 interleaved against 5.13. So the change kept the wait and gave up an order that is 0.15 shorter: 5.82 against 5.68, and 85.0 us from group 0 on where I had 77.9. These 7.1 us are the larger part of stage 1's 11.6.

**Start: a term that was too small.** The landing at 12 was chosen between 6 and 15; it was 15.93, past the late end. The reason that I gave for the late end is what e3 shows. The chain behind it took 14.3 instead of 13.7, 0.6 of the 4.5 us that the start was late.

**Handover: held.** 6.9 to the first attention matmul, 1.8 for the denominators, 10.1 to mask 4. e7 suggests that the denominators' share is real only because the products are gone.

**Block 0: the size came out by luck, the cause didn't.** 85.2 against 87.2, but the 4 us that I had charged to PE were in truth the 3.86 of the late tile behind fc2's row, and DVE's own part was 81.4 and not 83.2. I had PE at half clock in all steps with one-column work; its granted clock was 1.00 from 126 to 136 us, 0.83 from 136 to 156, and 0.50 to 0.52 only from 156 to 186. Yet PE stood right behind it: e4 took the tile's wait away and got half of it back as PE's, and in e2, e8 and e9 DVE waits 3.1, 3.3 and 14.9 us for PE's side. I looked for an adjacency wait from fc2's weights; the queue's order with the row that waits for DVE was in the code and I didn't follow it.

**Block 1: the size held**, 5.0 against 4.8; the four products stand there at 1.22 each, but no run takes them out.

**The rivals.** Half clock in stage 1 didn't come (1.00 throughout). "All prompt" is what e15 comes near to (1718 against 1712.5): two of its three conditions were nearly made by hand, with PE's start at 8.15 instead of 6 and 5.28 a group instead of 5.16. Half clock through block 0 is real, but not in this kernel: it came in e9. The upper end of the range had its room from that rival; that the time lies inside although stage 1 missed is due to room kept for something else, and so is luck.

## What to carry to other kernels

An engine that waits for its own results only to pass a signal on can pay for it at every turn (0.54 us here), and the profile may put that wait down to somebody else; let the one who needs the signal wait for the work's own semaphore. Loads that the first instruction needs may have to go alone: here it paid to hold back bulk loads that nobody needed yet, though they stood on another queue. Before an idle time is counted as gain, look what is next behind it; here a late tile, PE at half clock and GpSimd's products each stood behind another, and two edits that did away with the delay they were aimed at (e4, e7) moved the time by nothing that can be measured.

## What was not expected of the hardware

The same kernel can take quite different times: e9's runs lie 17 us apart, and go by the mean granted clock. In the one that has a trace PE was busy for all 60 us behind mask 4 at 0.50, with attention matmuls, denominators and one-column matmuls in turn, and got its clock back only behind them; in the changed kernel, with nearly the same instructions, the same stretch had 0.70. What tips it is open: keeping PE busy through the handover (e12) left a spread of 12 us.

ScalarE's queue was held too: issuing its tenth small load took 5.44 us beside x. The row of its queue's timeline in the changed kernel:

```profile
5.90 5.44 ACTq L420 DMA_DIRECT2D fcw<-in_fc_wt  x1
```

and in e3, where x of group 1 was held back:

```profile
6.10 0.47 ACTq L422 DMA_DIRECT2D fcw<-in_fc_wt  x1
```
